# Six of 18 token blocks normed and routed in the last tile of the scan stage, row stores on GpSimd's queue, one-hots shared between engines

## The diff under test

Norm and routing of a block move into a class `TokenNorm` with the same steps. The scan stage runs it for blocks 0 to 5, in the last tile and behind it, on PSUM banks 0 to 3; the routing stage runs it for blocks 6 to 17. The four stores of rows go from ScalarE's queue to GpSimd's, where the first needs to wait for nothing. The product `who[:, :, 0, :]` goes from VectorE to GpSimd. Of the 36 one-hots `at_p`, VectorE makes 18 in two instructions of nine, and ScalarE makes 18 with an Abs each and a Relu per nine. The row of the last block has a tensor of its own.

```diff
--- before.py
+++ after.py
@@ -238,7 +238,71 @@
     return absolute, relu, decayed, plus_one, minus_one, log
 
 
-def mamba(nc, m, L, wp, router):
+TS = 128
+D = 256
+WIDE = D + E
+NQ = TOK // P
+AHEAD = 6
+class TokenNorm:
+    def __init__(self, nc, m, L, ctx, new, router, eps, blocks, banks, space=None):
+        self.nc, self.m, self.router, self.eps, self.blocks, self.banks = nc, m, router, eps, blocks, banks
+        if space is None:
+            space = ctx.enter_context(nc.sbuf_tensor(f"{L}_sq", [P, 4 * D], F32))[:]
+        self.sem = {k: new(f"{L}_{k}") for k in "made sq sum ln rstd rows".split()}
+        self.sq = space.rearrange("p (b d) -> p b d", d=D)
+        self.ss = ctx.enter_context(nc.sbuf_tensor(f"{L}_ss", [P, 2, NQ], F32))
+    def made(self, n):
+        return self.m["ps"][:, self.banks[n % len(self.banks)], 0:WIDE]
+    def row(self, n):
+        q = self.blocks[n]
+        return self.m["last_row"][:] if q == NQ - 1 else self.m["Xn"][:, q * WIDE:(q + 1) * WIDE]
+    def tensor(self, pe, n):
+        q = self.blocks[n]
+        wait(pe, self.sem["rows"], n - len(self.banks) + 1)
+        for i in range(2):
+            mm = self.nc.tensor.matmul(self.made(n), self.m["X"][:, i, q * P:(q + 1) * P], self.router[:, i, :],
+                                       start=(i == 0), stop=(i == 1))
+        mm.then_inc(self.sem["made"], 1)
+    def scalar(self, act, n):
+        nc, sem, ss = self.nc, self.sem, self.ss
+        act.wait_ge(sem["made"], n + 1)
+        wait(act, sem["sum"], n // 2 - 1)
+        nc.scalar.activation(self.sq[:, n % 4, :], self.made(n)[:, 0:D], ACT.Square).then_inc(sem["sq"], 1)
+        if n % 2:
+            k = n // 2
+            act.wait_ge(sem["sum"], k + 1)
+            nc.scalar.activation(ss[:, 1, n - 1:n + 1], ss[:, 0, n - 1:n + 1], ACT.Ln, bias=self.eps, scale=1.0 / D
+                                 ).then_inc(sem["ln"], 1)
+            act.wait_ge(sem["ln"], k + 1)
+            nc.scalar.activation(ss[:, 1, n - 1:n + 1], ss[:, 1, n - 1:n + 1], ACT.Exp, scale=-0.5).then_inc(sem["rstd"], 1)
+    def reduce(self, dve, k):
+        n = 2 * k
+        dve.wait_ge(self.sem["sq"], n + 2)
+        self.nc.vector.tensor_reduce(self.ss[:, 0, n:n + 2], self.sq[:, n % 4:n % 4 + 2, :], AX, ALU.add
+                                     ).then_inc(self.sem["sum"], 1)
+    def scale(self, dve, k):
+        dve.wait_ge(self.sem["rstd"], k + 1)
+        for n in (2 * k, 2 * k + 1):
+            self.nc.vector.tensor_scalar(self.row(n), self.made(n), self.ss[:, 1, n:n + 1], None, ALU.mult
+                                         ).then_inc(self.sem["rows"], 1)
...
@@ -463,6 +528,10 @@
                     else:
                         pe.wait_ge(sem["res"], t - 1)
                     project_out(t - 1)
+                if not more:
+                    pe.wait_ge(sem["scan"], J * NT)
+                    for n in range(AHEAD // 2):
+                        norm.tensor(pe, n)
                 sum_y(t, r, 2)
 
             def pair(p):
@@ -471,6 +540,8 @@
                 tile(2 * p + 1, 1, (p + 1) // (TPB // 2), (p + 1) // (TPB // 2), 0 if last else 2)
 
             tile_pairs(pe, pair)
+            for n in range(AHEAD // 2, AHEAD):
+                norm.tensor(pe, n)
             sum_y(NT - 1, 1, Q - 1)
             pe.wait_ge(sem["res"], NT - 1)
             project_out(NT - 1)
@@ -610,6 +681,8 @@
 
             tile_pairs(act, pair)
             take_x(NT - 2)
+            for n in range(AHEAD):
+                norm.scalar(act, n)
             take_x(NT - 1)
 
 
@@ -700,7 +773,13 @@
                 tile(2 * p + 1, 1, p, last)
 
             tile_pairs(dve, pair)
+            dve.wait_ge(sem["z_in"], NT)
+            for k in range(AHEAD // 2):
+                norm.reduce(dve, k)
+                if k < AHEAD // 2 - 1:
+                    norm.scale(dve, k)
             gate(NT - 1, 1)
+            norm.scale(dve, AHEAD // 2 - 1)
 
 
         @block.gpsimd
...
@@ -850,25 +926,21 @@
         slot = sb("slot", [P, 2, NQ], U32)
         part = sb("part", [P, 2, 2, NQ], U32)
         partf = sb("partf", [P, 2, C2])
-        iob = sb("iob", [P, P], BF16)
         at_p = sb("at_p", [P, C2, P], BF16)
         at_k = sb("at_k", [P, C2, KT], BF16)
         who = sb("who", [P, C2, 2, KT], BF16)
-        back = sb("back", [P, 3, KT])
         at = [0]
 
         def dead(n):
             at[0] += n
             return wp[:, at[0] - n:at[0]]
 
-        space, big, tef = dead(WIDE), dead(2 * KD * E), dead(2 * KD)
+        big, tef = dead(2 * KD * E), dead(2 * KD)
         spread_mk = dead(C2 * E).rearrange("p (s c) -> p s c", s=2)
+        back = dead(3 * KT).rearrange("p (a k) -> p a k", a=3)
         eq, low = (dead(NQ * E).rearrange("p (q e) -> p q e", e=E) for _ in range(2))
-        sq = dead(4 * D).rearrange("p (b d) -> p b d", d=D)
+        norm = TokenNorm(nc, m, f"{L}b", ctx, new, gate, eps, range(AHEAD, NQ), range(8), dead(4 * D))
         block = ctx.enter_context(nc.Block())
-
-        def row(q):
-            return space if q == NQ - 1 else m["Xn"][:, q * WIDE:(q + 1) * WIDE]
 
         many = m["Xn"][:, 0:(NQ - 1) * WIDE].rearrange("p (q c) -> p q c", c=WIDE)
 
...
@@ -898,42 +964,32 @@
             pe.wait_ge(sem["lo"], 1)
             pe.wait_ge(sem["hi"], 1)
             for c in range(C2):
-                pe.wait_ge(sem["at_p"], c + 1)
+                if c % CG == 0 and c < CV:
+                    pe.wait_ge(sem["at_p"], c // CG + 1)
+                elif c % CG == 0:
+                    pe.wait_ge(sem["at_pa"], (c - CV) // CG + 1)
                 mm = nc.tensor.matmul(ps[:, 7, 0:2 * KT], at_p[:, c, :], who[:, c].rearrange("p a k -> p (a k)"),
                                       start=(c == 0), stop=(c == C2 - 1))
             mm.then_inc(sem["map"], 1)
 
         @block.scalar
         def _(act):
-            def send(k):
-                q, n = sum(SEND[:k]), SEND[k]
-                act.wait_ge(sem["rows"], q + n)
-                src = many[:, q:q + n, 0:D] if q + n < NQ else space[:, 0:D].unsqueeze(1)
-                nc.scalar.dma_start(m["tok_rows"][q * P:(q + n) * P, :].rearrange("(q p) d -> p q d", p=P), src
-                                    ).then_inc(s_sent, 16)
-
             nc.scalar.preload_act_table_set(EXP_LN)
-            for q in range(NQ):
...
-                if q in (9, 15):
-                    send(q // 6 - 1)
-            send(2)
-            send(3)
+            for n in range(NQ - AHEAD):
+                norm.scalar(act, n)
             act.wait_ge(sem["ask_e"], 1)
             if grouped:
                 nc.scalar.activation(val[:], val[:], ACT.Exp).then_inc(sem["expo"], 1)
             else:
                 nc.scalar.activation(one[:, 1, :], one[:, 0, :], ACT.Exp).then_inc(sem["expo"], 1)
+            act.wait_ge(sem["parts"], 1)
+            for k, c0 in enumerate(range(CV, C2, CG)):
+                for c in range(c0, c0 + CG):
+                    nc.scalar.activation(at_p[:, c, :], iota[:], ACT.Abs, bias=partf[:, 1, c:c + 1], scale=-1.0
+                                         ).then_inc(sem["away"], 1)
+                act.wait_ge(sem["away"], (k + 1) * CG)
+                nc.scalar.activation(at_p[:, c0:c0 + CG, :], at_p[:, c0:c0 + CG, :], ACT.Relu, bias=1.0, scale=-1.0
+                                     ).then_inc(sem["at_pa"], 1)
 
         @block.vector
         def _(dve):
@@ -941,27 +997,17 @@
             link(nc.vector.tensor_scalar(rev[:], iota[:, 0:E], -1.0, float(E), ALU.mult, ALU.add))
             link(nc.vector.memset(again[:], 1.0))
             nc.vector.memset(again[:, :, 0], 0.0)
-            nc.vector.tensor_copy(iob[:], iota[:])
             link(nc.vector.tensor_scalar(steps[:], iota[:, 0:K], float(TS), None, ALU.mult))
 
...
-            dve.wait_ge(sem["rows"], NQ)
+                    norm.scale(dve, k - 1)
+            dve.wait_ge(norm.sem["rows"], NQ - AHEAD)
             nc.vector.tensor_copy(lg[:, 0:NQ - 1, :], many[:, :, D:WIDE])
-            link(nc.vector.tensor_copy(lg[:, NQ - 1, :], space[:, D:WIDE]))
+            link(nc.vector.tensor_copy(lg[:, NQ - 1, :], m["last_row"][:, D:WIDE]))
 
             def first_max(values, w, top, mark, scratch, key):
 
@@ -1036,14 +1082,17 @@
             link(nc.vector.tensor_copy(slot[:], slotf[:]))
             nc.vector.tensor_scalar(part[:, 0], slot[:], 7, None, ALU.logical_shift_right)
             link(nc.vector.tensor_scalar(part[:, 1], slot[:], P - 1, None, ALU.bitwise_and))
-            link(nc.vector.tensor_copy(partf[:].rearrange("p a c -> p (a c)"), part[:].rearrange("p a s q -> p (a s q)")))
-            link(nc.vector.tensor_tensor(at_k[:], iota[:, 0:KT].unsqueeze(1).to_broadcast([P, C2, KT]),
-                                         partf[:, 0, :].unsqueeze(2).to_broadcast([P, C2, KT]), ALU.is_equal))
-            nc.vector.tensor_tensor(who[:, :, 0, :], at_k[:], iota[:, 0:C2].unsqueeze(2).to_broadcast([P, C2, KT]),
```

(68 more changed lines are left out.)

## The computation

```python
x = x + conv_ref(_ln_c(x), ...)                 # the scan stage
t = _to_tokens(x)                               # [4, 576, 256]
h = _ln_t(t)                                    # norm of each token
gate_logits = jnp.einsum('bsd,ed->bse', h, gate_w)
top_vals, top_idx = jax.lax.top_k(gate_logits, 2)
top_w = jax.nn.softmax(top_vals, axis=-1)
for e in range(8):
    out += comb[:, e:e + 1] * (gelu(h @ w1[e].T) @ w2[e].T)
t = t + out
```

## The kernel as it stood

| what | us |
|---|---|
| time, median of 3 runs (lowest, highest) | 1769.74 (1768.48, 1770.63) |
| the profiled execution: its time, its span | 1775.76, 1774.0 |
| layer 0: last sum of y of the scan stage starts | 513.80 |
| layer 0: routing starts, ends; first expert matmul | 518.4, 573.4; 583.0 |
| layer 1: last sum of y of the scan stage starts | 1431.34 |
| layer 1: routing starts, ends | 1437.2, 1494.5 |
| busy: TensorE, VectorE, GpSimd, ScalarE | 1415.5, 1194.2, 1152.8, 940.6 |
| GpSimd's product of 128x1536, mean of 192 | 3.18 |

### Profiler output for the unedited kernel

How to read it: one execution, slowest core, us unless ns; L and a number is a source line. 1 busy time by engine, 2 the same in 40 slices (tenths; PEclk the granted TensorE clock), 3 DMA queues, 4 the chain that set the end, 5 groups by cost and what they waited for, 6 DMA issues and landing times. The chain is left out here.

```text
span 1774.0 us, 26945 instructions
## 1 busy us (share of the span) xinstructions
PE 1415.5 (80%) x7982; PEld 980.3 (55%) x7983; DVE 1194.2 (67%) x1217; ACT 940.6 (53%) x1838; POOL 1152.8 (65%) x740
## 2 busy tenths in 40 slices
PE   7678777777662899999976777877778662999996
PEld 5334333333242899999964333333334242999996
DVE  3699999999966222222232999999999946444443
ACT  5788888888831111111136888888888730011112
POOL 0699999999950444444300899999999921355541
PEclk9999999999975899999988999999999975999999
DMA  2877877877837111111142787787787653111115
GB/s 106 184 173 157 179 167 163 176 164 169 178 127 316 36 36 38 35 38 35 27 146 59 175 177 166 165 177 161 171 177 163 135 233 122 37 47 47 47 44 175
DMA packets 76616, 227.58 MB, mean 128 GB/s; under 512 B 12064, under 2 KB 27808, under 8 KB 67104
## 3 DMA queue, kind: packets, MB, share of 16 engines
q1 hardware_dynamic: 63584, 199.81, 46.2%
q0 software_dynamic: 8256, 22.56, 4.1%
q10 hardware_dynamic: 4736, 4.72, 0.8%
HBM read 188.04 MB, written 38.99 MB: 128 GB/s over the span
## 5 line engine op out<-in xcount | busy, mean ns | idle before, releaser
L642 DVE TENSOR_TENSOR_SCAN L_h<-ps,L_h 128x770 f32<-128x770 f32 x384 | 658.1, 1746 | 25.7 <-ACT ps L526 24.9
L713 POOL TENSOR_TENSOR L_h<-L_h,L_cbq 128x1536 f32<-128x1536 f32 x192 | 607.6, 3176 | 12.4 <-DVE L_h L642 12.4
L526 ACT ACTIVATE ps<-L_dwq,L_negA 128x384 f32<-128x384 f32 x768 | 413.1, 573 | 134.6 <-DVE L_h L642 119.5
L723 POOL TENSOR_TENSOR L_h<-L_dwq,L_cbq 128x1152 f32<-128x1152 f32 x96 | 292.0, 3042 | 33.6 <-DMA L_cbq<-cb_rows 33.6
L386 PE MATMUL ps<-L_h,same 128*32 128x384 f32 x1536 | 184.7, 510 | 75.5 <-POOL L_h L713 75.5
L1354 ACT ACTIVATE L0e_hT<-ps 128x512 f32<-128x512 f32 x86 | 51.4, 597 | 266.7 <-PE ps L1320 266.7
L1372 DVE COPY Xn<-L_w 128x2048 f32 x86 | 107.4, 1251 | 122.7 <-PE ps L1320 110.0
L629 DVE TENSOR_TENSOR L_h<-L_dwq,ps 128x1536 f32<-128x1536 f32 x96 | 166.0, 1729 | 17.3 <-DMA L_dwq<-dw_rows 16.5
L1320 PEld LDWEIGHTS ps<-L1e_xT,Xn 128*128 128x128 f32 x1376 | 159.4, 195 | 2.7 <-DVE L1e_xT L1365 1.2
L1320 PE MATMUL ps<-L1e_xT,Xn 128*128 128x128 f32 x1376 | 160.1, 278 | 0.8 <-DVE L1e_xT L1365 0.8
L1320 PEld LDWEIGHTS ps<-L0e_xT,Xn 128*128 128x128 f32 x1376 | 159.3, 194 | 2.4 <-DVE L0e_xT L1365 1.3
(11 more groups left out here) (272 smaller groups left out, 2056.4 us busy)
## 6 DMA issues: line engine op xcount, KB each, us to landing
L_dwq<-dw_rows SPq DMA_DIRECT2D x192, 384.0 KB, 6.6
L_cbq<-cb_rows SPq DMA_DIRECT2D x192, 288.0 KB, 10.8
dw_rows<-L_dw SPq DMA_DIRECT2D x48, 384.0 KB, 2.3
L_w<-in_up SPq DMA_DIRECT2D x16, 1024.0 KB, 12.1
L_w<-in_down SPq DMA_DIRECT2D x8, 1024.0 KB, 29.7
L_w<-results SPq DMA_DIRECT2D x32, 256.0 KB, 6.1
L_w<-in_down SPq DMA_DIRECT2D x8, 512.0 KB, 24.1
tok_rows<-Xn ACTq DMA_DIRECT2D x4, 768.0 KB, 19.7
```

Source lines behind the costliest of these rows:

```text
L526: nc.scalar.activation(da(c), dwq[:, r, c % Q, 0, :], ACT.Exp, scale=negA[:, 0, c:c + 1]).then_inc(sem["da"], 1)
L642: nc.vector.tensor_tensor_scan(h_pair(r, j), da_pair(j), h_pair(r, j), 0.0, ALU.mult, ALU.add).then_inc(sem["scan"], 1)
L713: nc.gpsimd.tensor_tensor(hc[:, Q * k:Q * k + Q, :], driven(r, k), spread(cbq[:, r, k, :]), ALU.mult).then_inc(sem["hc"], 1)
L723: nc.gpsimd.tensor_tensor(driven(r, k)[:, g:Q], dwq[:, r, g:Q, 1, :], cbq[:, r, Q + 3 - k, :].unsqueeze(1).to_broadcast([P, Q - g, T]), AL ...
```

## Forecast, written ahead of the run

Nothing overlaps with the experts around the two routing stages, so savings there count fully: 17.4 - 4.5 + 15.3 - 3.5 = 24.7 us, less 2.7 us for GpSimd's queue, giving 1747.7 us, range 1739 to 1760.

## Measured

New time over old: 0.9904, so faster.

| | kernel before | changed kernel |
|---|---|---|
| time, median (lowest, highest), us | 1770.18 (1768.48, 1775.79) | 1754.17 (1751.48, 1756.45) |
| ratio, 95% interval | | 0.9904 (0.9877 to 0.993) |
| profiled execution: time, span, us | 1775.76, 1774.0 | 1753.52, 1751.3 |

A forecast was written before the change was run, and what follows sets the result against it.

The forecast's parts named there:

- the queue of the stores: Routing stage: with the last store off ScalarE's queue, about 9.0 us go in layer 0 and 6.9 us in layer 1.
- The 2.7 us that the prediction took off: Whole kernel: allowance against the net 24.7 us gain for stores on GpSimd's queue, whose cost no profile row showed.
- Moving six blocks into the scan stage: Norm in routing: six fewer blocks and two store issues save 6.2 us per layer; scan stage ends 4.5 and 3.5 us later.
- TensorE's clock would rise during the added matmuls: Tail of the scan stage: clock starts at 0.50 and rises after about 4 us, as TensorE stays busy.
- in layer 0 the weights still stream until about 568 us, just before TensorE would want them, so the gain survives: Layer 0, before the experts: weight loads end about 568 us, so they take nothing from its 17.4 us minus 4.5 us.
- 17.4 us of savings: Layer 0 routing: sum of fewer blocks 6.2, stores about 9.0 and map step 2.2 us, before the longer tail.
- The map step: Slot map in routing: halved one-hots and one product off VectorE, GpSimd taking about 3.2 us for it; 2.2 us saved.
- The way to the other side: Tail and routing: clock stays 0.50, GpSimd's queue blocks; only 6.2 us per layer gained, about 1777 us; slower given 0.04.

## Afterwards

### Why the prediction was right

The forecast was 1747.7 us, range 1739 to 1760; the changed kernel took 1754.17 us, 0.9904 (0.9877 to 0.993) of the kernel before. Direction and range held; the gain was 17 us by the ratio (16 by the medians) where 22 were forecast. In what follows the times are those of one stretch per layer, from the moment ScalarE adds the result of the scan stage's last tile but one to X up to the first matmul of the experts: first the tail of the scan stage, then the routing stage (norm of the blocks, choice of experts, map of slots to tokens), then the first gather of tokens.

**The main cause is the queue of the stores.** The last of four stores of token rows, issued by ScalarE while 16 MB (layer 0) or 12 MB (layer 1) of expert weights were loading, held that engine for 12.65 us, and a 0.22 us exponential that VectorE needed stood behind it. In layer 1 the same store held it for 7.04 us. With the stores on GpSimd's queue VectorE's idle time fell from 10.14 us to none and from 7.24 to 0.39 us, and the step from the logits to the counts got 8.8 and 6.5 us shorter, where 9.0 and 6.9 were forecast. With this move alone the kernel took 0.9899 (0.9883 to 0.9914) of the kernel before, beside 0.9894 (0.9879 to 0.991) for the whole change; with the whole change except this move it took 0.9981. The 2.7 us that the prediction took off for an unknown cost of GpSimd's queue weren't needed: each issue took 0.57 to 1.07 us, and the path had 0.33 us of it, in a small copy on VectorE that took 0.49 us beside an issue and 0.16 us before. By chance that allowance made up for part of what the forecast missed further on.

**Moving six blocks into the scan stage gave nothing that the times show.** The prediction took 6.2 us per layer from the norm of the routing stage and added 4.5 and 3.5 us to the tail of the scan stage. Against the kernel before, the tail grew by 3.8 and 3.1 us and the norm shrank by 8.2 and 6.2 us. How much of that is the stores' can't be told: with all 18 blocks in routing and the stores moved the norm took 19.1 to 22.0 us in seven readings, and 21.9 and 21.6 us before. That TensorE's clock would rise during the added matmuls was right: granted 0.50 until 510, 0.95 from 510 to 513, 1.00 after. But with all blocks back in the routing stage the kernel took 1750.3 us, 0.9878 (0.9861 to 0.9895), no slower than the changed kernel: the stretch was 4.0 us shorter in layer 0 and 0.4 us longer in layer 1.

**The step that failed is "in layer 0 the weights still stream until about 568 us, just before TensorE would want them, so the gain survives".** It left the end of the loads where it had been, but the loads start when the scan stage ends. With the forecast's own 4.5 us of longer tail they would end at 572.5, while its 17.4 us of savings put the first up matmul (583.0 before) at 570.1. In the kernel before, the weights' last packets moved between 564 and 565 (not at 568), about 46 us after the first load was issued at 518.4; in the changed kernel they moved between 572 and 573, about 51 us after 521.4. So the loads ended later for two reasons: they started 3.8 us later in the stretch, as the tail was longer, and they took some 5 us longer. What made them longer is not shown; the stores, which took 20 to 29 us to land from ScalarE's queue and 11 to 13 us from GpSimd's, and the first gathers moved beside them. The routing stage, 18.5 us shorter from its start to `take` (the token numbers for the gathers), ended inside the loads. Windows of the changed kernel, three of layer 0 (the second is that of the first gathers, the third that up to the first up matmul) and two of layer 1 (the second is that of the gathers):

```profile
core 0: us, PE busy (x) PEld busy (x) DVE busy (x) ACT busy (x) POOL busy (x), PEclk, DMA share, GB/s
551.00:559.00 8.00, 2.92 (x36) 2.56 (x36) 5.82 (x13) 3.44 (x10) 0.34 (x1) 0.50 1.02 423
559.00:568.80 9.80, 0.00 (x0) 0.00 (x0) 2.37 (x2) 1.27 (x1) 6.45 (x10) 0.50 1.01 413
568.80:574.40 5.60, 1.12 (x5) 0.75 (x5) 0.69 (x1) 0.00 (x0) 2.43 (x5) 0.50 0.51 185
1462.00:1472.70 10.70, 2.92 (x36) 2.56 (x36) 8.37 (x14) 5.98 (x15) 2.77 (x1) 0.50 0.45 179
1472.70:1479.00 6.30, 0.05 (x1) 0.05 (x1) 2.37 (x2) 1.28 (x1) 5.28 (x9) 0.50 0.15 43
```

In layer 0 the DMA engines were still full (share 1.01) during the gathers; in layer 1, with 4 MB less to load, their share was 0.15. The first gather, from GpSimd's first instruction to the first transposes, took 9.86 us in layer 0 and 6.22 us in layer 1 (6.48 and 6.18 us before), and TensorE then waited 4.41 us for the down weights. These two terms, 3.4 us for the gather and 3.5 us for the step to the first up matmul, cost 6.9 us that the forecast hadn't; with the norm some 2 us better than forecast, at a clock that was still 1.00 when routing began, layer 0 gained 7.8 us where 12.9 were forecast, and layer 1 10.9 us where 11.8 were. The second term is shown by experiment: with the wait moved to the first down matmul the idle time was 0.78 us and the kernel took 0.9878 (0.986 to 0.9897).

The first term follows the loads in the traces of all kernels built here. In the changed kernel one gather took 6.5 us from issue to landing (median of the first four), against 3.1 us before. In layer 0 the gather step took 9.55 to 9.86 us in the six profiles where it began 37.6 to 40.8 us after the first load, 8.46 and 7.76 us in two at 41.9 and 42.0 us, and 6.46 to 6.52 us in six where it began after 44.5 us or more. GpSimd's queue had carried the stores in four of those last six, so the queue is not the reason. No single edit isolates the loads: with half of the down weights of layer 0 set to zero in place of a load, the gather began 10.4 us later and past all loads, 7.7 us of it for GpSimd's memsets, which held up a copy on VectorE.

**The map step, which builds the map of slots to tokens, was priced at 2.2 us and gave 1.56 us.** The prediction gave GpSimd 3.2 us for one of the two products and expected the other, on VectorE, to keep its 0.62 us. It took 3.25 us, ending 0.4 us after GpSimd's 2.77 us. With both on VectorE they took 1.77 and 0.62 us, and the step took 9.86 us instead of 10.80 us.

The way to the other side that the prediction named, the clock staying at 0.50 in the tail and GpSimd's queue blocking behind the weights, didn't come about in either part: the clock was at 1.00 from 510.5 in layer 0 and by 1420.3 in layer 1, and no store took GpSimd more than 1.07 us to issue.

### What to carry to other kernels

Keep stores off the queue of an engine whose next small result somebody waits for, as long as bulk loads fill the DMA engines. Here the issue of the last and smallest store, 128 KB, held the engine for 12.65 us, while the two first, of 768 KB, took 0.4 us each, so a short first issue proves nothing for the last. Before shortening a stage that runs beside bulk loads, work out when the loads end, counted from where they start: work moved ahead of that start delays them by as much as it lengthens what is before them. And a wait for data belongs in front of the first instruction that reads it, not at the top of the stage: that one line took 3.6 us of idle time off TensorE here.

### What the runs showed of the hardware

- The issue of one DMA of 128 KB held ScalarE for 12.65 and 7.04 us before the change, and 12.75 and 9.27 us with the stores put back on it, while SyncE's queue was loading weights at 410 to 430 GB/s; on GpSimd the same store took 0.57 us to issue. The two stores of 768 KB before it on ScalarE took 0.37 to 0.39 us each, and the third, of 640 KB, 1.21 to 3.20 us.
- A gather of tokens took 6.5 us from issue to landing (median of four) with the DMA engines at a share of 1.01, and 3.1 us in the kernel before, with their share at 0.12.
- A tensor_scalar of 1548 bf16 elements per partition on VectorE took 0.62 us alone and 3.25 us beside a tensor_tensor of GpSimd that took 2.77 us. A copy of 8 fp32 elements took 0.16 us alone, 0.49 us beside the issue of a store on GpSimd, and 8.15 us beside a store's issue and 7.05 us of GpSimd memsets, while in the same stretch nothing else of VectorE ran. The ends fit a wait and not a slower run: 551.76 against GpSimd's 551.34 in the first case, 546.31 against 546.29 in the last. The Trainium skill (SBUF — State Buffer, section "Who interferes with whom") has copies and tensor_scalar in VectorE's two-port modes take an exclusive lock on a port pair shared with GpSimd, so that the loser blocks for the whole instruction; the trace agrees, with 0.4 us between GpSimd's end and VectorE's in the first case. The recorded starts (548.51 on VectorE, 548.57 on GpSimd) don't show which of the two came first. A TENSOR_REDUCE and a TENSOR_TENSOR of VectorE beside the issue of the last store (535.90 to 536.47) took 0.30 and 0.31 us, as in the kernel before.
- TensorE's clock at the start of routing differed between profiles of the same code: the norm of 18 blocks took 19.1 to 22.0 us and that of 12 blocks 13.7 to 16.8 us. In the changed kernel 43 matmuls ran in the first 9.6 us at a granted 1.00 in layer 0, and in layer 1 the first 3.4 us had 8 matmuls at 0.51, after the same tail. What decides between the two is open.
